# Three VectorE passes a head pair instead of four in a masked softmax, with a TensorE-built addend

### What is the reference?

```
alpha = leaky_relu(a[node] + b[edge], 0.2)          # a: per node and head, b: per hyperedge and head
amax  = segment_max(alpha, node)
alpha = exp(alpha - amax[node])
asum  = segment_sum(alpha, node)
alpha = alpha / (asum[node] + 1e-16)
out_e = segment_sum(Binv[edge] * alpha * x_i, edge)
```

### What does the change do?

The heads of a half are now two even and two odd ones. For an even head ScalarE has no pass before the exponential: `leaky` takes min(0.8 * (-b), 0.8 * a) and adds 0.2 * (-b), both tables made once, and `masked` adds `lc` as before. For an odd head VectorE has no `leaky`: ScalarE computes relu(0.8 * (a + b)) into `over`, TensorE builds `lc` - 0.2 * b in PSUM (`raise_counts`), and `masked` subtracts that from `over` and finds the maximum, which a pass over one column negates. TensorE copies `lc` into PSUM through a fp32 identity matmul once a bucket and adds 0.2 * b of one odd head (and takes that of the head before away) by a bf16 matmul with 12 rows, three bf16 parts of each of four rows. There is one `raised` buffer of three banks. `OE` is packed into five banks to make room. The odd head goes first in each half, and the scaling of the last half's sums stands between the second `leaky` and the `negative`. The rest of the diff makes the constants and changes what is kept for the next phase (`k.u`).

```diff
+            x, rest = Pb[0:R, 1, :], Pb[0:R, 2, :]
+            second = Pb[0:R, 3, :].bitcast(BF16)[:, 0:HC]
+            dve.wait_ge(s_row, 48)
+            o(dve.tensor_scalar(x, x, 0.2, None, ALU.mult))
+            o(dve.tensor_copy(rows, x))
+            o(dve.tensor_tensor(rest, x, rows, ALU.subtract))
+            o(dve.tensor_copy(second, rest))
+            o(dve.tensor_tensor(rest, rest, second, ALU.subtract))
+            o(dve.tensor_scalar(rows, rows, part[:, 0:1], None, ALU.mult))
+            o(dve.scalar_tensor_tensor(rows, second, part[:, 1:2], rows, ALU.mult, ALU.add))
+            o(dve.scalar_tensor_tensor(rows, rest, part[:, 2:3], rows, ALU.mult, ALU.add))
+            dve.sem_inc(s_pick, 1)
+            for j in range(HALF):
+                dve.wait_ge(s_be[j // 2], 16)
+                dve.wait_ge(s_rest, j + 1)
+                dve.tensor_scalar(nbe[:, j, :], nbe[:, j, :], 0.8, None, ALU.mult).then_inc(s_most, 1)
+            dve.wait_ge(s_most, HALF)
...
             def leaky(i, u, h):
 
-                dve.wait_ge(s_low, i * HEADS + h + 1)
-                dve.scalar_tensor_tensor(Pb[:, h, :], nb[:, h, :], ai[:, u, h:h + 1], low[:, h % HALF, :],
-                                         ALU.subtract, ALU.min).then_inc(s_x, 1)
+                dve.scalar_tensor_tensor(Pb[:, h, :], nbe[:, h // 2, :], ai[:, u, h:h + 1], nbr[:, h // 2, :],
+                                         ALU.min, ALU.add).then_inc(s_even, 1)
 
             def masked(i, u, h):
 
-                dve.wait_ge(s_x, i * HEADS + h + 1)
+                if h % 2:
+
+                    dve.wait_ge(s_over, i * HALF + h // 2 + 1)
+                    dve.wait_ge(s_up, i * HALF + h // 2 + 1)
+                    dve.sem_inc(idle["dve"], 1)
+                    dve.tensor_tensor_reduce(Pb[:, h, :], over[:, h // 2, :], raised[:, 0:HC], 1.0, -CEIL, ALU.subtract, ALU.max,
+                                             top[:, u, h // 2:h // 2 + 1]).then_inc(s_m, 1)
+                else:
+
+                    dve.wait_ge(s_even, i * HALF + h // 2 + 1)
+                    dve.sem_inc(idle["dve"], 1)
+                    dve.tensor_tensor_reduce(Pb[:, h, :], Pb[:, h, :], lc[:, u, :], 1.0, CEIL, ALU.add, ALU.min,
+                                             ntop[:, u, h:h + 1]).then_inc(s_m, 1)
+
+            def negative(i, u, h):
+
+                dve.wait_ge(s_m, i * HEADS + (h ^ 1) + 1)
                 dve.sem_inc(idle["dve"], 1)
-                dve.tensor_tensor_reduce(Pb[:, h, :], Pb[:, h, :], lc[:, u, :], 1.0, CEIL, ALU.add, ALU.min,
-                                         ntop[:, u, h:h + 1]).then_inc(s_m, 1)
+                dve.tensor_scalar(ntop[:, u, h:h + 1], top[:, u, h // 2:h // 2 + 1], -1.0, None, ALU.mult).then_inc(s_neg, 1)
...
                 dve.wait_ge(s_pm, i * 2 + g + 1)
                 dve.sem_inc(idle["dve"], 1)
+                if g == 0:
+                    dve.wait_ge(s_ai, i + 1)
+                    dve.sem_inc(idle["dve"], 1)
                 leaky(i, u, h)
-                leaky(i, u, h + 1)
+                if g == 0:
+                    dve.wait_ge(s_kept, i + 1)
+                    dve.sem_inc(idle["dve"], 1)
+                masked(i, u, h + 1)
                 if before:
                     inverse(*last)
+                leaky(i, u, h + 2)
+                if before:
+                    scale(*last)
+                negative(i, u, h + 1)
                 if g == 0:
                     dve.wait_ge(s_lc[u], loaded)
-
-                    dve.wait_ge(s_kept, i + 1)
                     dve.sem_inc(idle["dve"], 1)
                 masked(i, u, h)
-                if before:
-                    scale(*last)
-                leaky(i, u, h + 2)
-                masked(i, u, h + 1)
-                leaky(i, u, h + 3)
+                masked(i, u, h + 3)
+                negative(i, u, h + 3)
                 masked(i, u, h + 2)
-                masked(i, u, h + 3)
...
+            def relu(i, u, j, used):
+                h = 2 * j + 1
                 if used is not None:
 
-                    act.wait_ge(s_x, used)
+                    act.wait_ge(s_m, used)
                     act.sem_inc(idle["act"], 1)
-                if h == 0:
+                if j == 0:
                     act.wait_ge(s_ai, i + 1)
                     act.sem_inc(idle["act"], 1)
-                act.activation(low[:, h % HALF, :], nb[:, h, :], ACT.Identity, bias=ai[:, u, HEADS + h:HEADS + h + 1],
-                               scale=0.2).then_inc(s_low, 1)
+
+                act.activation(over[:, j, :], nbo[:, j, :], ACT.Relu, bias=ai[:, u, h:h + 1], scale=-0.8).then_inc(s_over, 1)
...
             def exp(i, u, h):
-                act.wait_ge(s_m, i * HEADS + h + 1)
+
+                if h % 2:
+                    act.wait_ge(s_neg, i * HALF + h // 2 + 1)
+                else:
+                    act.wait_ge(s_m, i * HEADS + (h ^ 1) + 1)
                 act.sem_inc(idle["act"], 1)
-                act.activation(Pb[:, h, :], Pb[:, h, :], ACT.Exp, bias=ntop[:, u, h:h + 1], scale=-1.0,
+                act.activation(Pb[:, h, :], Pb[:, h, :], ACT.Exp, bias=ntop[:, u, h:h + 1], scale=1.0 if h % 2 else -1.0,
                                accum_out=asum[:, u, h:h + 1]).then_inc(s_e, 1)
...
                 def ahead(j):
+
                     if g == 0:
-                        lower(i, u, HALF + j, i * HEADS + j + 1)
+                        relu(i, u, 2 + j, (i - 1) * HEADS + HALF + 2 * j + 1 if before else None)
                     elif more:
-                        lower(i + 1, 1 - u, j, i * HEADS + HALF + j + 1)
-                h = g * HALF
+                        relu(i + 1, 1 - u, j, i * HEADS + 2 * j + 1)
                 if g == 1 and before:
                     keep(i - 1, 1 - u)
-                ahead(0)
                 if g == 0 and more:
                     split(i + 1, 1 - u)
+                ahead(0)
+                exp(i, u, h + 1)
                 ahead(1)
                 exp(i, u, h)
-                ahead(2)
-                exp(i, u, h + 1)
-                ahead(3)
+                exp(i, u, h + 3)
                 exp(i, u, h + 2)
-                exp(i, u, h + 3)
...
+            def raise_counts(u, j, freed, loaded):
+
+                if freed is not None:
+                    pe.wait_ge(s_m, freed)
                     pe.sem_inc(idle["pe"], 1)
-                    for c, w in banks(0, HYPER):
-                        for j in range(HALF):
-                            h = g * HALF + j
-                            last = pe.matmul(OE[CH * j:CH * j + CH, g, c:c + w], xs[:, h, :], Pb[:, h, c:c + w],
-                                             start=False, stop=True, skip_group_check=True)
-                    last.then_inc(s_pm, 1)
+                if j == 0:
+                    pe.wait_ge(s_lc[u], loaded)
+                    pe.sem_inc(idle["pe"], 1)
+                    for c, w in banks(0, HC):
+                        pe.matmul(raised[:, c:c + w], k.ident[:, :], lc[:, u, c:c + w], start=True, stop=True)
+                for c, w in banks(0, HC):
+                    last = pe.matmul(raised[:, c:c + w], pick[:, j, :], rows[:, c:c + w], start=False, stop=True,
+                                     skip_group_check=True)
+                last.then_inc(s_up, 1)
+
+            def messages(k2, g):
+                pe.wait_ge(s_xs, k2 + 1)
+                pe.sem_inc(idle["pe"], 1)
+                for c, w in banks(0, HYPER):
+                    for j in range(HALF):
+                        h = g * HALF + j
+                        last = pe.matmul(OE[CH * j:CH * j + CH, at(g, c):at(g, c) + w], xs[:, h, :], Pb[:, h, c:c + w],
+                                         start=False, stop=True, skip_group_check=True)
+                last.then_inc(s_pm, 1)
+
+            def bucket(i, u, loaded):
+                raise_counts(u, 0, i * HEADS - 1, loaded)
+                raise_counts(u, 1, i * HEADS + 1, None)
+                messages(i * 2 - 1, 1)
+                raise_counts(u, 2, i * HEADS + 3, None)
+                raise_counts(u, 3, i * HEADS + 5, None)
+                messages(i * 2, 0)
```

More of the change, by code:

```diff
@@ L736, in phase_softmax @@
         CEIL = 1e28
-        nb = sb("negative_b", [P, HEADS, HC], F32)
-        lc = sb("log_counts_in", [P, 2, HC], F32)
-        low = sb("low", [P, HALF, HC], F32)
-        Pb = sb("Pb", [P, HEADS, HC], F32)
-        a2 = sb("a2", [P, NTILE, 2 * HEADS], F32)
-        ai = sb("ai", [P, 2, 2 * HEADS], F32)
+        nbo = sb("negative_b_odd", [P, HALF, HC], F32)
+        nbe = sb("negative_b_even_most", [P, HALF, HC], F32)
+        nbr = sb("negative_b_even_rest", [P, HALF, HC], F32)
+        lc = k.oeT[:, :, 0:HC]
+        over = sb("relu_odd", [P, HALF, HC], F32)
+        rows = k.iota16[0:3 * HALF, :].bitcast(BF16)
+        pick = sb("row_picks", [3 * HALF, HALF, P], BF16)
+        Pb = sb("Pb", [P, HEADS, HC], F32)
```

(137 more changed lines are left out.)

### Where does the old version spend its time?

One profiled execution on the slowest core, in us unless ns is written; L12 is line 12 of the kernel. 1 busy time (PEld: TensorE's weight loads), 2 busy tenths in 40 slices (PEclk: granted clock), 3 DMA queues, 4 the chain that ended last, 5 costly groups with the idle time before them and its releaser, 6 DMA issues. The chain is left out here.

```text
span 7022.5 us, 109855 instructions
## 1 busy us (share of the span) xinstructions
PE 4437.7 (63%) x22368; PEld 2723.7 (39%) x22368; DVE 4547.5 (65%) x9569; ACT 2346.5 (33%) x4072; POOL 3506.9 (50%) x3296
## 2 busy tenths in 40 slices
PE   6999977776333333466666665555555554499962
PEld 3455533333000010244444444333333333488841
DVE  8999977777999999655555556333333335533345
ACT  0000024444999999311111112100000000366632
POOL 1000036564555555477777774566666664433354
PEclk9999999998666656677777777777677766799975
DMA  0000036565101101144554446344444454465321
GB/s 5 17 10 10 10 72 127 123 130 134 30 26 30 30 26 30 46 91 91 91 90 91 91 90 109 118 127 127 128 131 129 129 189 92 140 193 189 117 76 64
DMA packets 269650, 622.52 MB, mean 89 GB/s; under 512 B 73846, under 2 KB 141913, under 8 KB 261371
## 3 DMA queue, kind: packets, MB, share of 16 engines
q0 software_dynamic: 154032, 378.88, 24.8%
q1 hardware_dynamic: 108330, 210.72, 8.8%
q10 hardware_dynamic: 7200, 32.03, 1.1%
HBM read 402.96 MB, written 187.10 MB: 84 GB/s over the span
## 5 line engine op out<-in xcount | busy, mean ns | idle before, releaser
L112 POOL DMA_INDIRECT slots_by_target<-pay,target_slot x831 | 950.6, 1144 | 668.2 <-PE OE L966 428.5
L1043 POOL DMA_INDIRECT rowsS<-hyperedge_rows,idxS x928 | 1050.9, 1132 | 387.8 <-issue 249.7
L1499 POOL DMA_INDIRECT rows<-h_table,idxT x880 | 909.0, 1033 | 504.9 <-PE pm L1519 245.1
L1519 PE MATMUL pm<-rows,ohT 128*128 128x257 f32 x1760 | 718.2, 557 | 609.9 <-issue 307.6
L1580 DVE TENSOR_TENSOR big<-big,pm 128x257 f32 x880 | 372.3, 423 | 917.2 <-issue 698.8
L966 PE MATMUL OE<-Pb,xs 128*32 128x512 f32 (+1 forms) x2352 | 412.5, 866 | 736.8 <-DVE xs L830 466.2
L1519 PEld LDWEIGHTS pm<-rows,ohT 128*128 128x128 f32 x1760 | 420.9, 268 | 885.5 <-issue 827.9
L656 PE MATMUL running<-onehot_edge,onehot_node 128*128 128x512 bf16 (+1 forms) x2784 | 579.8, 361 | 200.1 <-SPq L588 141.2
L448 PE MATMUL placed_sums<-onehot_tile,onehot_row 128*128 128x464 f16 x3328 | 670.8, 360 | 0.3 <-DVE onehot_tile L515 0.3
L1096 PE MATMUL pmS<-rowsS,ohS 128*128 128x256 f32 x1856 | 636.1, 503 | 47.4 <-DVE rowsS L1217 26.1
L605 POOL DMA_DIRECT2D log_counts<-snap x49 | 46.7, 954 | 1123.9 <-ACT snap L683 1123.9
(11 more groups left out here) (345 smaller groups left out, 7341.8 us busy)
## 6 DMA issues: line engine op xcount, KB each, us to landing
expert_inputs<-zeroE SPq DMA_DIRECT2D x64, 1024.0 KB
w_resident<-in_L_gnn_w_dram SPq DMA_DIRECT2D x128, 512.0 KB
log_counts<-snap POOLq DMA_DIRECT2D x49, 625.5 KB
negative_log_counts<-log_counts ACTq DMA_DIRECT2D x49, 625.5 KB, 3.3
negative_log_counts<-no_edge POOLq DMA_DIRECT2D x49, 625.5 KB
log_counts_in<-negative_log_counts SPq DMA_DIRECT2D x49, 625.5 KB
xt<-expert_inputs POOLq DMA_DIRECT2D x161, 128.0 KB, 2.4
expert_outputs<-ye POOLq DMA_DIRECT2D x161, 128.0 KB, 2.7
```

The source lines that it names most:

```text
L112: self.pool.indirect_dma_start(self.table[:, :], bass.IndirectOffsetOnAxis(ap=self.slot[:, c:c + 1], axis=0), self.pay[:, c, :], None, bou ...
L1043: pool.indirect_dma_start(rows[:, n % B, q, :], None, k.OEB[:, :], bass.IndirectOffsetOnAxis(ap=idx[:, n * Q + q:n * Q + q + 1], axis=0), ...
L1499: pool.indirect_dma_start(rows[:, n % B, q, 0:FEAT], None, k.H[:, :], bass.IndirectOffsetOnAxis(ap=idx[:, n * Q + q:n * Q + q + 1], axis=0 ...
L1519: pe.matmul(pm[:, q, 0:FEAT + 1], oh[:, u, q, :], rows[:, u, q, :], start=True, stop=True).then_inc(s_mm, 1)
```

### How long did it take before?

| what | value |
|---|---|
| time, median of 3 runs | 7026.77 us (7026.66 to 7027.58) |
| the profiled execution | 7024.13 us, span 7022.5 us |
| busy over the span | PE 63%, DVE 65%, ACT 33%, POOL 50% |
| stage of the softmax | first `leaky` at 1735.9 us, last at 2863.2 us |
| in 2200 to 2500 us of it | DVE busy 300.0 of 300 us, ACT 291.0, PE 108.6 |

### Faster or slower?

Run time went down by 1.8%.

The kernel now takes 6906.94 us (median of 8 runs, 6896.63 to 6917.57), against 7029.25 us (median of 8 runs, 7020.15 to 7047.65) before: a ratio of 0.9823, 95% interval 0.981 to 0.9836. It is 122 us faster. The profiled execution after took 6886.64 us, less than any of these eight.

What follows compares the result with a forecast made beforehand. VectorE set the pace before; after, a 9.6 us loop through ScalarE and VectorE would bind, with TensorE making about 20.1 us a bucket. Saving 145 us less 15 of setup nets -130: 6900 us, range 6845 to 7010.

Steps and rivals of the forecast that it cites:

- The pace of VectorE: Softmax, each half: VectorE is left with 9.2 us, two leaky passes (2.9), four masked ones (5.7) and small ones.
- the loop that I said would bind: Softmax, each half: ScalarE's exponentials, relu and sum, 7.3 us, then VectorE's inverse, leaky, scale and negation, 2.2: about 9.6 us.
- TensorE comes onto the path: Once a bucket, the next bucket's copy waits for the last odd head and stands behind messages, bringing about 20.1 us a bucket.
- the time from the scaling to a usable table: TensorE's messages, copy and row update in line: 4.2 + 4.2 + 1.1 us at the low clock; VectorE wants the table after 6.0.
- case with all of it at the low clock: TensorE's messages, copy and row update all at the low clock: the wait makes the bucket 22.5 us.
- The clock: TensorE, busy about 70%, runs the identity copy mostly at the high clock: 2.1 us at 2.4 GHz, 4.2 at 1.2.
- The setup: Before the first bucket, added VectorE passes cost some 15 us.
- The way to the other side: TensorE stays at 1.2 GHz, delays messages freeing `Pb`; bucket stays 23.1 us, setup is lost, 7042 us; chance of slower 0.06.

### Why was the prediction right, and where its terms were off?

**The main cause.** The softmax phase was bound by VectorE, busy 200.00 of 200 us, with ScalarE close behind at 194. The change took two of eight passes a half from VectorE and two of eight from ScalarE, and the bucket went from 23.06 us to 20.48: 49 x 2.58 = 126 us, of which 122 us show in the time. With two VectorE passes a half put back, and all else left as changed, the kernel took 7074 us beside 7046 for the kernel before: 0.4% slower, the whole gain gone. With only ScalarE's two passes given back (each relu done twice) it stood at 0.998 of the time before. So the gain is VectorE's, and it could be had because ScalarE was relieved as well.

**The pace of VectorE: right; the loop that I said would bind: it did not.** The prediction gave VectorE 9.2 us a half and a loop through the sums (exponentials, inverse, scaling, negation) 9.6 us, which would bind. The half without waits took 9.14 us in the trace. With the copy of the log counts left out, two halves took 18.71 us where that loop would have asked for 19.2. The loop was over-counted by at least 0.2 us a half. The half without waits shows where: from the end of one negation (2300.53) to the end of the sum (2307.69) are 7.2 us, against 7.3 predicted, but inverse, leaky, scale and negation take 1.85 us (2307.81 to 2309.66), against 2.2. So the loop is about as long as VectorE's own passes: in that half the sum was ready only 0.12 us before VectorE took its inverse (2307.81). With the relu done twice VectorE did wait for the sums, up to 2.3 us; there ScalarE was busy 192 of 200 us, so that was ScalarE's pace and does not show that the loop binds.

**TensorE comes onto the path: right, and under-sized.** The prediction put messages, copy and row update behind one another and expected VectorE to lose about 0.9 us a bucket to them. It lost 2.20 (11.34 - 9.14): 1.76 us waiting for the table, 0.26 us waiting for `Pb`, and 0.18 us because a pass that waits no longer overlaps the end of the one before it. The potential of the passes alone, 23.06 - 2 x 9.14 = 4.78 us a bucket or 234 us, was therefore paid out only by half; TensorE's line kept 108 us of it.

The step that was mis-sized is the time from the scaling to a usable table: 6.0 + 0.9 = 6.9 us by the prediction's figures, 8.46 in the trace. The copy made 0.8 us of the difference (2.90 against 2.1), the messages 0.2 (4.39 against 4.2), and 0.6 us were put at nothing: 0.43 from the start of the scaling to that of the messages, 0.17 from the end of the row update to the masked pass. The prediction's case with all of it at the low clock was also added up a little short, 19.2 + 4.2 + 4.2 + 1.1 - 6.0 = 22.7 us and not 22.5.

Three runs show that it is this line. With the copy left out the kernel was 78 us faster than as changed. With the scaling 1.5 us later it was 107 us slower, though VectorE did the same passes. With TensorE's idle times filled by streams that add zero it was 78 us faster. A fourth run did not bear it out: with the scaling 1.4 us earlier, which was expected to save some 60 us, the kernel took the same time (0.9825 of the time before, against 0.9823). The row update ahead of the messages took 1.20 us and let them start only 0.56 us earlier, the copy took 0.20 us longer, and VectorE stalled 0.50 us a bucket between inverse and scaling.

**The clock: right in kind, the copy under-sized.** I expected TensorE, busier than before, to make the copy mostly at the high clock, in 2.1 us where the low clock would take 4.2. The granted clock of the phase rose from 0.61 to 0.74, a mixture of 1.2 and 2.4 GHz. The messages just ahead of the copy still took 4.39 us, as in the kernel before, after a stretch in which TensorE had idled 2.86 and 0.77 us around one 0.93 us row update, and the copy took 2.90 us against 2.37 in the run with its gaps filled, where 0.95 was granted. The Trainium skill, "TensorE: Matmul & The Clock Gate", in "HAM oscillation — how this bites in real kernels", describes matmul bursts that each start throttled because the engine waits between them, and advises to restructure so that it stays warm; the trace agrees, with 0.74 as built and 0.95 with the gaps filled, though there the gaps were filled and the loop was not restructured. The Trainium skill, "FP8 and Floating Point Precision", under "TensorE Precision Notes", says that true fp32 makes four passes through the array; by that page 1251 columns would be an estimated 2.1 us at 2.4 GHz, and the 2.37 us of the copy is 0.3 us above that.

**The setup: over-sized.** The prediction charged 15 us for the passes that make the constants. The first `leaky` began only 5.5 us later (1741.4 against 1735.9 us), and 3.0 of these were there before the setup: the fill of `Pb` ahead of it began at 1722.7 us instead of 1719.7. In the run with the scaling moved later, which has the same setup, the fill began at 1720.0 and the first `leaky` at 1739.0. The setup thus cost some 2.5 to 3 us. Before, VectorE had waited 14.25 us at that point for the tables to land and for ScalarE's first pass; the new passes fill that time:

```profile
1735.92 2.96 DVE L811 SCALAR_TENSOR_TENSOR Pb<-negative_b,ai,low 128x1251 f32<-128x1251 f32 x2 [14.25 <-ACT low L897]
...
1725.67 0.86 DVE L843 TENSOR_SCALAR Pb<-Pb 12x1251 f32<-12x1251 f32 x1
...
1733.34 1.51 DVE L850 SCALAR_TENSOR_TENSOR iota<-Pb,row_part,iota 12x1251 bf16<-12x1251 f32 x1
...
1741.39 1.52 DVE L860 SCALAR_TENSOR_TENSOR Pb<-negative_b_even_most,ai,negative_b_even_rest 128x1251 f32<-128x1251 f32 x1 [0.28 <-DVE negative_b_even_most L855]
```

These are the first `leaky` before, with its wait, and then the first and the last of the row passes, 9.2 us from one end to the other, and the first `leaky`, in the timeline of the changed kernel.

**The sum.** Predicted: -145 us from the buckets, +15 from the setup, 6900 us. Measured: -126 and +5.5, 6907 us. The two errors, 19 and 10 us, have opposite signs, so the total is better than its parts. The same holds inside the bucket: 19.2 + 0.9 = 20.1 us was predicted, 18.28 + 2.20 = 20.48 came of it. VectorE's pace was put 0.9 us too long and the loss to TensorE 1.3 us too short, 45 and 64 us over 49 buckets. That these cancel is luck; the mechanism, VectorE relieved and TensorE's line on the path once a bucket, was right.

**The way to the other side** was that TensorE would stay at 1.2 GHz and its line would stretch the bucket back to 23.1 us. Its messages did run largely at that clock, but the copy behind them did not, and the bucket stayed 2.6 us shorter. How near it was is seen with the scaling moved 1.5 us later, where the bucket took 22.84 us and the kernel was 0.25% faster than before the change instead of 1.8%.

### What carries over to other kernels?

When two engines are both near their limit, count what a change takes from each: a pass saved on one is paid out only as far as the other is relieved too, and then as far as the engine that received the work delivers in time. For work handed to an engine that was idle, sum its line from the event that releases it to the event that needs it, in its own queue order and at the clock that its gaps leave it, not its busy share: here 69% busy still meant 2 us of waiting per bucket. Setup passes on an engine that waits for loads anyway cost only what sticks out beyond the wait.

### What did the runs show of the hardware that was not expected?

- Giving TensorE more to do made the kernel faster: streams against zero weights, 39 a bucket, raised the granted clock from 0.74 to 0.95 and took 78 us off. Zero weights did not keep the clock from rising.
- The bucket took 20.48 us in the changed kernel and in the one with the scaling moved earlier, although their waits differ (1.76 and 0.26 us against 1.39 us and two stalls of 0.25). No run here says whether that is chance.
- Reading one operand of the masked pass from PSUM cost nothing: 1454 ns against 1458 ns for the pass that reads both from SBUF in the same kernel (means over 1900 to 2700 us; the one subtracts and takes the maximum, the other adds and takes the minimum).
